# One gather per step instead of one per chunk in the first two passes of a graph kernel

**Profiler page.** One profiled execution on the slowest core, in us unless ns is written; L12 is line 12 of the kernel. 1 busy time (PEld: TensorE's weight loads), 2 busy tenths in 40 slices (PEclk: granted clock), 3 DMA queues, 4 the chain that ended last, 5 costly groups with the idle time before them and its releaser, 6 DMA issues.

```text
span 12316.3 us, 189182 instructions
## 1 busy us (share of the span) xinstructions
PE 8185.3 (66%) x23193; PEld 5508.3 (45%) x23193; DVE 7478.3 (61%) x27417; ACT 1035.7 (8%) x2744; POOL 9037.0 (73%) x9521
## 2 busy tenths in 40 slices
PE   3666666666666666666666666797666666666665
PEld 2444444444444444444444444455444444444443
DVE  6666667766667666666655544466555555555556
ACT  1011111111111111111100000140000000000001
POOL 7777777777777777777777777716777777777777
PEclk8555555555555555555555555695555555555555
DMA  4222222222222222222222222373222222222222
GB/s 127 53 53 53 53 53 54 53 53 53 53 53 56 71 53 54 53 53 53 53 53 53 53 58 53 111 301 83 53 53 53 53 53 53 53 53 53 54 53 66
DMA packets 425649, 794.90 MB, mean 65 GB/s; under 512 B 155180, under 2 KB 257320, under 8 KB 411960
## 3 DMA queue, kind: packets, MB, share of 16 engines
q0 software_dynamic: 303136, 621.43, 19.3%
q10 hardware_dynamic: 51534, 121.58, 2.6%
q1 hardware_dynamic: 69834, 39.79, 1.2%
HBM read 647.32 MB, written 134.85 MB: 64 GB/s over the span
## 4 chain that ended last, share of the span: by engine, by line
POOL 63%; issue 22%; DMA 9%; PE 4%; SPq 2%; DVE 1%; DVEq 0%; ACT 0%; ACTq 0%; POOLq 0%
POOL rings L534 42%; POOL rings L548 20%; DMA rings<-gather_table,walk 6%; DMA rings<-typed_rows,base 3%; PE bank L723 3%; PE bank L668 1%; SPq L463 1%; POOL walk L519 1%; SPq L466 0%; SPq L492 0%; PE bank L727 0%; PE bank L698 0%; DMA tabs<-in_dst 0%; SPq L467 0%; SPq L458 0%
## 5 line engine op out<-in xcount | busy, mean ns | idle before, releaser
L668 PE MATMUL bank<-rings,O 128*128 x20496 | 7551.8, 485 | 3901.4 <-SPq L458 3620.0
L668 PEld LDWEIGHTS bank<-rings,O 128*128 128x128 f32 x20496 | 5042.4, 309 | 6381.7 <-issue 6351.4
L534 POOL DMA_INDIRECT rings<-gather_table,walk x6250 | 5920.7, 947 | 2004.8 <-issue 1757.5
L548 POOL DMA_INDIRECT rings<-typed_rows,base x3125 | 2962.3, 948 | 986.7 <-issue 867.0
L1291 DVE TENSOR_TENSOR base<-base,bank 128x128 f32 x6444 | 1859.8, 289 | 2823.9 <-PE bank L668 2668.6
L1415 DVE TENSOR_TENSOR base<-base,bank 128x129 f32 x3804 | 1103.1, 290 | 1783.0 <-PE bank L668 1671.8
L1282 DVE TENSOR_SCALAR O<-iota_f,walk 128x128 f32<-128x128 f32 x6444 | 1874.5, 291 | 5.2
L1367 DVE TENSOR_SCALAR O<-iota_f,tabs 128x128 f32<-128x128 f32 x3804 | 1338.3, 352 | 3.3
L810 ACT COPY bank<-base 128x256 f32<-128x256 f32 (+1 forms) x921 | 333.4, 362 | 4791.5 <-DVE base L1148 4188.7
L1148 DVE COPY_PREDICATED base<-bank,held 128x256 f32<-128x256 int32 (+1 forms) x921 | 460.2, 500 | 0.0
L1145 DVE COPY_PREDICATED base<-bank,base 128x256 f32<-128x256 int32 (+1 forms) x921 | 459.6, 499 | 0.0
(11 more groups left out here) (186 smaller groups left out, 1734.5 us busy)
## 6 DMA issues: line engine op xcount, KB each, us to landing
rings<-gather_table,walk POOLq DMA_INDIRECT x6250, 2.5
typed_rows<-work ACTq DMA_DIRECT2D x66, 1024.0 KB, 4.3
rings<-typed_rows,base POOLq DMA_INDIRECT x3125, 2.5
typed_rows<-base ACTq DMA_DIRECT2D x32, 1024.0 KB, 4.3
gather_table<-work SPq DMA_DIRECT2D x15, 448.0 KB, 4.4
residual<-work SPq DMA_DIRECT2D x14, 448.0 KB, 3.5
residual<-walk ACTq DMA_DIRECT2D x14, 448.0 KB, 5.3
work<-in_x SPq DMA_DIRECT2D x13, 448.0 KB, 5.0
```

The source lines that it names most:

```text
L534: pool.indirect_dma_start(ring3[:, n % SLOTS, 0:D], None, tabs_d[p], rows_at(src_t[:, n:n + 1])) \
L548: pool.indirect_dma_start(ring3[:, n % SLOTS, 0:D], None, typed_d, rows_at(idx_s[:, column(2, n):column(2, n) + 1])) \
L668: pe.matmul(to[:, 0:width], O[:, o, :], rings[:, bass.ds(slot * HW, width)], start=True, stop=True).then_inc(step_summed[p], 1)
```

**Starting point.**

| | before |
|---|---|
| median of 3 runs | 12318.53 us |
| the profiled execution | 12318.27 us, its span 12316.3 us |
| PE busy | 8185.3 us (66%) |
| DVE busy | 7478.3 us (61%) |
| POOL (GpSimd) busy | 9037.0 us (73%) |
| ACT busy | 1035.7 us (8%) |
| mean granted TensorE clock | 0.533 |
| chain that ended last | POOL 63%, issue 22%, DMA 9%, PE 4% |

**Reference program.**

```python
# x: (12500, 128) f32; src, dst: 400000 edges, sorted by dst; dst = 12500 * u**2, u uniform
h = relu(layernorm(x))
# layer 1: two rounds of normalised propagation, then the mean of the three
deg = segment_sum(ones, dst);  norm = rsqrt(deg)[src] * rsqrt(deg)[dst]
cur, out = h, h
for _ in range(2):
    cur = segment_sum(cur[src] * norm[:, None], dst);  out = out + cur
x = x + out / 3
# layer 2: relational layer with 16 edge types, summed by src
h = relu(layernorm(x))
h_all = einsum('ni,tio->tno', h, einsum('tb,bio->tio', alpha, weight))
m = segment_sum(h_all[edge_type, dst] * (edge_weight / max(segment_sum(edge_weight, src)[src], 1e-12))[:, None], src)
x = x + layernorm(m) * gamma + beta + bias + h @ w_self
```

**Modification.** In the first two passes GpSimd gathers once per step (3222 times a pass) instead of once per chunk (3125). Slot and landing of a step are then constants, TensorE waits on the gather's own semaphore, and GpSimd waits on `step_summed` itself. The index column of a step is chosen from src by the same selection matmul that chooses its destination rows, a span of 128 steps at a time, so that the transposes of src at the start, and their copies, are gone. SyncE relays for the third pass alone. The sort keys of the edges are written beside src (into `nat_e`) and no longer over it, since src is now read during the first pass.

```diff
-        walk = sb("walk", [P, NATW + SPANS * P])
+        walk = sb("walk", [P, 2 * SPANS * P])
...
-        src_t = walk[:, 0:NATW].bitcast(U32)
-        rel_t = walk[:, NATW:NATW + SPANS * P]
+        src_t = walk[:, 0:SPANS * P].bitcast(U32)
+        rel_t = walk[:, SPANS * P:2 * SPANS * P]
...
# SyncE
-            def relay(p):
+            def relay():
...
-                        sp.wait_ge(rows_gathered[n % SLOTS], landings(p, n))
-                        sp.sem_inc(landed[p], 1)
+                        sp.wait_ge(rows_gathered[n % SLOTS], landings(2, n))
+                        sp.sem_inc(landed, 1)
...
-                    sp.wait_ge(row_loaded, 16)
-                relay(p)
...
# GpSimd
-                if p == 0:
-                    pool.wait_ge(edges_copied, -(-NATC // 4))
-                for n in range(CHUNKS):
-                    after(pool, slot_free[p], n - SLOTS + 1)
+                for n in range(STEPS):
+                    if p == 0 and n % P == 0:
+                        pool.wait_ge(span_done, n // P + 1)
+                    after(pool, step_summed[p], n - SLOTS + 1)
                     pool.indirect_dma_start(ring3[:, n % SLOTS, 0:D], None, tabs_d[p], rows_at(src_t[:, n:n + 1])) \
                         .then_inc(rows_gathered[n % SLOTS], 16)
...
# TensorE
-            pe.wait_ge(src_cast, 1)
-            for n, j0 in enumerate(range(0, NATC, 4)):
-                after(pe, edges_copied, n - 1)
-                for j in range(j0, min(j0 + 4, NATC)):
-                    w = P if j < WHOLE else REST
-                    t = pe.transpose(bank[n % 2][:, (j - j0) * P:(j - j0) * P + w], nat_s[0:w, j * P:(j + 1) * P],
-                                     ident[0:w, 0:w])
-                t.then_inc(edges_transposed, 1)
...
-                    if p:
-                        v = flat(wgts, g)
-                        for i, (k, q) in enumerate(sources):
-                            mm = pe.matmul(bank[3][:, 2 * P:3 * P], v[:, q * P:(q + 1) * P], sel[:, k, :],
-                                           start=i == 0, stop=i == len(sources) - 1)
+                    v = flat(wgts, g) if p else nat_s
+                    for i, (k, q) in enumerate(sources):
+                        mm = pe.matmul(bank[3][:, 2 * P:3 * P], v[:, q * P:(q + 1) * P], sel[:, k, :],
+                                       start=i == 0, stop=i == len(sources) - 1)
                     mm.then_inc(rel_made, 1)
...
+            def edge(p, s, to):
+
+                pe.wait_ge(onehot_ready[p], s + 1)
+                pe.wait_ge(rows_gathered[s % SLOTS], landings(p, s))
+                pe.matmul(to[:, 0:D], O[:, s % LEAD, :], ring3[:, s % SLOTS, 0:D],
+                          start=True, stop=True).then_inc(step_summed[p], 1)
...
-                    step(p, s, s, s, s % LEAD, bank[s % LEAD], D)
+                    edge(p, s, bank[s % LEAD])
...
# ScalarE
-            def src_copied(n):
-                a = n * 4 * P
-                w = min(4 * P, CHUNKS - a)
-                act.wait_ge(edges_transposed, n + 1)
-                act.copy(src_t[:, a:a + w], bank[n % 2][:, 0:w]).then_inc(edges_copied, 1)
...
# VectorE
-            link(dve.memset(dst_a[:, rest].bitcast(I32), -1))
+            link.inc(dve.memset(dst_a[:, rest].bitcast(I32), -1))
+            link(dve.memset(nat_s[:, rest], 0.0))
...
                     if p == 0:
-                        link(dve.tensor_copy(rel_t[:, m * P:(m + 1) * P], bank[3][:, P:2 * P]))
+                        link.inc(dve.tensor_copy(rel_t[:, m * P:(m + 1) * P], bank[3][:, P:2 * P]))
+                        link(dve.tensor_copy(src_t[:, m * P:(m + 1) * P], bank[3][:, 2 * P:3 * P]))
```

More of the change, by code:

```diff
@@ L260, in build @@
                  sb("words_1", [1, (FULL * G_SPANS + L_SPANS) * P // 4], I32)]
-        ends = [sb(f"ends_{k}", [1, NATW // 4], I32) for k in range(2)]
+        ends = sb("ends", [1, NATW // 4], I32)
         wself, rows = base[:, Y_FIRST:Y_FIRST + D], sb("rows", [P, 3, D])
@@ L285, in build @@
         x1 = [walk[:, a:a + GW].rearrange("p (b f) -> p b f", f=P)
-              for a in [k * GW for k in range(3)] + [NATW + k * GW for k in range(3)]]
+              for a in [k * GW for k in range(3)] + [SPANS * P + k * GW for k in range(3)]]
         xin = [a.rearrange("p (b f) -> p b f", f=P) for a in
@@ L305, in build @@
         iotas_made, zero_made, consts_ready, edges_ready = sems("iotas_made zero_made consts_ready edges_ready")
-        dve_done, src_cast, edges_transposed, edges_copied, pads_set = \
-            sems("dve_done src_cast edges_transposed edges_copied pads_set")
+        dve_done, src_cast, pads_set = sems("dve_done src_cast pads_set")
         keys_made = sem("keys_made")
@@ L326, in build @@
         rows_gathered = several("rows_gathered", SLOTS)
-        landed, slot_free = several("landed", 3), several("slot_free", 3)
+        landed, slot_free = sems("landed slot_free")
         onehot_ready, step_summed, y_added = (several(n, 3) for n in ("onehot_ready", "step_summed", "y_added"))
@@ L386, in landings @@
         def landings(p, n):
-            return 16 * (p * ((CHUNKS - n % SLOTS - 1) // SLOTS + 1) + n // SLOTS + 1)
+            return 16 * (p * ((STEPS - n % SLOTS - 1) // SLOTS + 1) + n // SLOTS + 1)
         def key_unit(u):
@@ L393, in key_unit, with first_step, column @@
             return slice(0, P if 2 * u < WHOLE else REST), cols
[L395 to L401, removed]
+        def first_step(n):
+            return n if n < LC else LS + (n - LC) // GC * GS + (n - LC) % GC
+        def column(n):
+            return n + FULL * GC if n < LC else n - LC
         def span_number(p, g, m):
@@ L441, in _ @@
                 sp.dma_start(rows[:, k, :], v.partition_broadcast(P)).then_inc(small_loaded, 16)
-            sp.wait_ge(ends_ready, 1)
-            sp.dma_start(ends[0][:, :].rearrange("o (t c) -> o t c", c=P // 4), end_w[:, :]).then_inc(row_loaded, 16)
             for g in range(GROUPS):
@@ L449, in _ @@
                     x_in(g + XS)
-            def relay(p):
+            def relay():
                 for k in range(CREDIT // 16):
-                    sp.sem_inc(landed[p], 16)
+                    sp.sem_inc(landed, 16)
                 for n in range(CHUNKS + BEHIND):
                     if n < CHUNKS:
-                        sp.wait_ge(rows_gathered[n % SLOTS], landings(p, n))
-                        sp.sem_inc(landed[p], 1)
+                        sp.wait_ge(rows_gathered[n % SLOTS], landings(2, n))
+                        sp.sem_inc(landed, 1)
                     m = n - BEHIND
                     if 0 <= m < CHUNKS - SLOTS:
-                        at = column(p, m)
+                        at = column(m)
                         if at % 4 == 0:
-                            word = sp.value_load(ends[p // 2][0:1, at // 4:at // 4 + 1], min_val=0,
-                                                 max_val=(1 << 28) - 1)
+                            word = sp.value_load(ends[0:1, at // 4:at // 4 + 1], min_val=0, max_val=(1 << 28) - 1)
                         blk = (word >> (7 * (at % 4))) % P if at % 4 else word % P
-                        sp.wait_ge(step_summed[p], blk + (first_step(p, m) + 1))
-                        sp.sem_inc(slot_free[p], 1)
+                        sp.wait_ge(step_summed[2], blk + (first_step(m) + 1))
+                        sp.sem_inc(slot_free, 1)
             for p in range(2):
@@ L492, in _ @@
                 sp.dma_start(sums[g], rows_of(xres[1], node_group(g))).then_inc(s_loaded, 16)
-            sp.wait_ge(row_loaded, 32)
-            relay(2)
+            sp.wait_ge(row_loaded, 16)
+            relay()
             for g in range(GROUPS):
@@ L546, in _ @@
             for n in range(CHUNKS):
-                after(pool, slot_free[2], n - SLOTS + 1)
+                after(pool, slot_free, n - SLOTS + 1)
                 pool.indirect_dma_start(ring3[:, n % SLOTS, 0:D], None, typed_d,
-                                        rows_at(idx_s[:, column(2, n):column(2, n) + 1])) \
+                                        rows_at(idx_s[:, column(n):column(n) + 1])) \
                     .then_inc(rows_gathered[n % SLOTS], 16)
@@ L570, in _ @@
             pe.matmul(bank[3][:, 0:N_BLOCKS], ones_sq[:, :], cumx, start=False, stop=True).then_inc(cum_made, 1)
-            pe.transpose(bank[4][0:NATC, 0:P], first_f[:, 2, :], ident[:, :]).then_inc(ends_turned, 1)
-            pe.wait_ge(src_cast, 1)
-            for n, j0 in enumerate(range(0, NATC, 4)):
-                after(pe, edges_copied, n - 1)
-                for j in range(j0, min(j0 + 4, NATC)):
-                    w = P if j < WHOLE else REST
-                    t = pe.transpose(bank[n % 2][:, (j - j0) * P:(j - j0) * P + w], nat_s[0:w, j * P:(j + 1) * P],
-                                     ident[0:w, 0:w])
-                t.then_inc(edges_transposed, 1)
             for k in range(len(COUNTED) - 1):
@@ L595, in key_move @@
```

(53 more changed lines are left out.)

**After the run.** Change in run time: +1.9%.

The changed kernel takes 12549.17 us (12547.76 to 12550.81, 8 runs) against 12318.0 us in 8 runs of the kernel before: 231.2 us more, a ratio of 1.0187 with a 95% interval of 1.0176 to 1.0198. Forecast were 12556 us and 237 us more.

A forecast was written before the change was run, and what follows sets the result against it. The prediction took the two passes over the gather table as bound by GpSimd, 1.25 us per gather. First pass 121.5, start 2 and second pass 114 make 237 us; 12318.5 + 237 = 12556 us, range 12530 to 12580 us.

The forecast's parts named there:

- What bounds it: Two passes over the gather table: GpSimd sets the pace, 0.95 us busy plus 0.30 us gap, 1.25 us per gather.
- The gap: Before each gather: the 0.30 us belongs to the instruction, so waiting on step_summed instead of slot_free gains nothing.
- the rival that the prediction named: Gap before gathers: partly relay wait, shrinks 0.1 us, gives back 644 us, ends near 11910 us; chance of faster 0.04.
- The first pass: First pass over the gather table: 97 more gathers at 1.253 us each cost 121.5 us.
- The start: Before the first pass: the wait for the first span of index columns costs about 2 us more.
- The second pass: Second pass: only 91 extra gathers ahead of step 3125 count, 114 us; those beside the projection are free.
- What was removed: Relay, register reads and src transposes at the start: none lies on the path, so removing them gains nothing.

**Why the prediction was right.**

The main cause of the 231.2 us is the gathers that were added, at the pace of GpSimd (1.25 us each): of the 194, the 188 (97 and 91) that stand ahead of the projection that is interleaved with the last 97 steps of the second pass. With the changed kernel cut back to 3125 gathers a pass and everything else kept, the time was 12291.7 us, beside 12297.4 us for the kernel before the change: no loss is left. With the second pass alone cut back it was 12409.9 us, about half of the loss.

- What bounds it. The prediction took the two passes as bound by GpSimd at 0.95 us busy and 0.30 us of gap per gather. That held: the changed kernel issues 802 gathers in 1000 us, the kernel before 800. TensorE had room: it waited 2813.8 us for the rows of its steps.
- The gap. It was taken as part of the gather, because the gathers of dst rows at the start, which wait for no slot relay, show the same 0.30 us. With one wait for eight gathers in place of eight the kernel took 12528.1 us beside 12527.4 us (worked out: 12297.4 us, the kernel before beside it, times the measured ratio of 1.0187, with 13 us either way). So the rival that the prediction named, a gap that is partly the wait on the relay, shrinks by 0.1 us and gives a time near 11910 us, had no part in it.
- The first pass. Forecast 121.5 us for 97 gathers; taking them out again gave 118.1 us. The size was 3% over.
- The start. Forecast 2 us more, since the first gather must now wait for the first span of index columns. In the trace it did wait for it, but went out at 178.98 us and not at 181.00 us (177.9 to 180.0 us in the four experiments): the 98 gathers of dst rows ahead of it took 1066 ns in the mean and not 1121 ns, and the last of them began at 157.0 instead of 161.5 us, although the first began 0.8 us later. The term was 4 us off, with the wrong sign. What the prediction left out is that these gathers are stretched by VectorE. Two lines of the kernel before show it (start us, us):

```profile
65.84 1.09 DVE L1040 SCALAR_TENSOR_TENSOR work<-base,work 128x896 f32<-128x896 f32 x1 [0.23 <-DVE nmr L1024]
...
66.33 1.43 POOL L519 DMA_INDIRECT walk<-in_dst,chunk_u  x1 [0.31 <-issue]
```

  A gather that begins while such an operation runs, one of 128x896 elements with both inputs in SBUF (the memory on the chip), ends 0.82 us after the operation does: 66.93 + 0.82 us here, and 0.81 to 0.82 us after it for all 31 gathers of the kernel before that began with more than 0.13 us of such an operation to run, and for 26 of 27 in the changed kernel. Beyond 945 ns each, the 98 gathers took 17.2 us there and 11.9 us in the changed kernel, 5.3 us less, which is the 4.5 us and the 0.8 us. The Trainium skill, in "SBUF — State Buffer", Who interferes with whom, says that a VectorE instruction with two inputs in SBUF contends with a GpSimd instruction that reads SBUF; the trace agrees. Why fewer gathers meet such an operation in the changed kernel was not tried; the transposes of src and their copies are gone from that stretch, and the packing of the block ends on VectorE too.
- The second pass. The prediction said that only gathers ahead of step 3125 (the first of the last 97 steps) count, 91 of them, 114 us, because the last 97 steps run beside the projection. Leaving out 94 gathers ahead of it gave 117.5 us, 1.25 us each, which makes 114 us for 91. Leaving out the 97 gathers of the last 97 steps gave 2.1 us, which is not to be told from nothing. A sum that had charged all 194 gathers alike would have come to 194 x 1.25 = 243 us. The 91 came from the distribution of dst, and the traces bear it out: from the start of the second pass to the projection the kernel before sends 3062 gathers and the changed kernel 3153.
- What was removed. SyncE's relay, the register reads and 40630 of 189182 instructions were forecast to be worth nothing. The changed kernel with the old number of gathers, which has none of them, was 5.7 us under the kernel before, ratio 0.9995 with an interval of 0.9986 to 1.0005. Of that, 3.7 us would be the three gathers that this run sends fewer than the kernel before ahead of the projection, and 2 us are the earlier start. It held.

In the forecast's own terms the measurements give 118.1 us for the first pass, 2 us less for the start and 91 x 1.25 = 114 us for the second pass, 230 us in all as against 237 us forecast and 231.2 us measured. The steps between the four times (118.1 + 117.5 - 5.7 = 229.9 us) add up by construction; what tells is that each part has the size of its number of gathers.

The page of the profile needs care here. It books 1539.9 us of the gathers' idle time to the products on TensorE, and in the chain that ended last GpSimd has 37% and DMA landings 30%, where GpSimd had 63% and DMA 9% before. Read alone, that says that the gathers now wait for TensorE. But taken one by one, 6409 of the 6444 gathers have the same 0.30 us ahead of them, whatever releaser is named, and so have the gathers of dst rows with nothing to wait for. The releaser is the event that happened last inside a gap of fixed length. In a loop of gather, landing, product and freed slot, events follow each other at the same pace and one of them mostly falls into the gap. The real waits are the other 35 gaps, 113 us in all; 30 of them, 3.0 us each, lie at the end of the second pass.

The busy time of a gather is not the time of its data either. It is 0.94 us, and the rows land 2.5 us after the issue (the median). The Trainium skill, in "Perfetto Trace Analysis", DMA Instruction — SWDGE (GPSIMD), says that the recorded end of a DMA instruction of GpSimd is the end of descriptor generation and not of the data's movement; the trace agrees with that, since GpSimd starts the next gather 1.25 us after the last one, ahead of its landing. So the landing time is hidden behind the 32 slots, and the start-to-start spacing is what a further gather costs.

**What to carry to other kernels.**

Where one engine issues at a fixed pace and the others wait for it, a simplification that removes waits, relays and register work elsewhere is worth next to nothing, and one more instruction on that engine costs its whole period. Count the instructions that a change adds to the engine that sets the pace, multiply by the spacing from start to start (not the busy time), and count only those ahead of the point from which another engine sets the pace. Test whether a short idle gap is a wait by looking for the same gap on instructions that have nothing to wait for.

**What the runs showed of the hardware.**

The same kernel before took 12318.0 us where the result was measured and 12297.43 us where the experiments ran, 20.6 us less over 9473 gathers, 2.2 ns each. The profile of the kernel before, taken at 12318.27 us, has a median gather of 947 ns; those of the changed kernel (12525.97 us) and of all four experiments have 944 ns. The eight timed runs of the changed kernel took 12547.8 to 12550.8 us, so the same kernel too is found at either pace. The difference of 0.17% is a tenth of the loss that was studied, five times the error of the forecast's start term, and shows in unchanged code as well, so that two profiles are first compared on a part that the change did not touch.

A gather issued by GpSimd while VectorE runs a long operation on two inputs in SBUF is held up by it: 0.94 us became up to 1.87 us in the start of the kernel before, and the gather ended 0.82 us after the operation. In the two passes the median gather took 944 to 947 ns.
